# Token list by one-hot matmuls, projections beside the routing, causal masks by GpSimd selects: one transformer layer on one core

## The chip, the cores and the metric

The kernel runs on one core of one Trainium2 chip. The metric is the device time of one launch in microseconds (us); the time before the change is the median of three runs.

## What is computed

One layer on 4096 tokens of width 256: a layernorm, then causal attention with 16 heads of width 16 beside a mixture of 8 experts (top 2 of 8, capacity 1280, hidden width 1024), both added to the input. Cut to what matters:

```python
x = L0_attn_hidden_states                       # (1, 4096, 256)
xn = layernorm(x)
# attention, 16 heads of 16; heads 0, 1, 2 weight the keys of one third of the tokens by 1.6
q, k, v = split(xn @ c_attn_w + c_attn_b)
scores = where(causal, q @ k.T / 4, finfo.min)
attn = softmax(scores); attn[0:3] = renormalized(attn[0:3] * mult)
a = (attn @ v) @ c_proj_w + c_proj_b
# experts: for k in (0, 1)
eid, gate = top_k(softmax(xn @ router_w.T), 2)   # gates normalized over the two
pos = cumsum(one_hot(eid))[eid] - 1; keep = pos < C
buf[eid * C + pos] = xn * keep                   # the tokens of each expert, gathered
y = gelu(buf @ w1) @ w2
m = sum over k of y[slot] * gate * keep
out = x + a + m
```

## The kernel before, in words

The program has five stages, each a block in which every engine runs its own instruction list and waits on semaphores; all engines meet at a block's end. TensorE is PE, VectorE is DVE, ScalarE is ACT, GpSimd is POOL, and SyncE (SP) issues most transfers.

1. **Tokens** (to 64 us): layernorm of 8 chunks of 512 tokens (`xn_scratch`), their transposes (`xT_all`), the values `v_all`, the router's `logits`.
2. **Queries** (64 to 204 us, `stage_queries`). DVE first makes `scale4` from the norms that PE sums (`norms`), then the routing, a chain of small operations that each wait for the one before (`link`): one-hot rows of the two experts of each token, counts by PE (`count`, two matmuls), positions, slots (`slot_in`, `slot_out`), and for each of the 71 blocks of 128 slots its expert (`expert_of`). Then 8 chunks by 4 feature groups, 32 units, go through: two f32 matmuls of PE into `psQ`; ACT scales into `t_st` (L539) and casts to f16 (L544); DVE subtracts for the low part (L649); SP stores both parts, 256 KB, to `qk_scratch` (L489). ACT starts only when `expert_of` is there (`routed`). Each of four staging buffers must have landed before it is written again (`q_stored`). Beside this POOL writes the token numbers to `list_scratch` in DRAM: 64 indirect transfers of 128 numbers of 4 bytes each (L515), in groups of 8. SP also loads the expert weights `w2_sb`, 8 of 1 MB; the last four only when the chunks whose space they take are done.
3. **Experts** (to about 740 us). The list is read back (L709), transposed by PE (L803) and cast to `tokens` (L768); then POOL gathers the tokens of each block, and PE does both layers, 71 blocks in order.
4. **Attention** (to 2328 us, `stage_attend`). A head's causal half is walked in 36 quads `QUADS`: query tiles `qt` of 512 from 7 down to 0, and for each the key groups `b` of 512 from 0 to `qt`; `b == qt` is the diagonal quad. For a quad, PE makes four score pieces (`scores`, L1275, a ring of three banks `psS`), ACT takes their exponent into `probs` (L1205), and PE multiplies by the values (`products`, L1297) one quad later, after the third or fourth score piece of the next quad. A diagonal quad of `qt > 0` has three pieces, of 512, 384 and 256 + 128 columns. Between the score pieces PE makes score tiles of the next head or half (`tile`, L1255, ring of four banks `psM`), of which DVE takes row maxima (L1129), since the exponent needs them. On a diagonal the causal mask is added in PSUM by two small matmuls after each score piece (`add_mask`, L1242). After a query tile ends, ACT copies `psO` (L1212) and SP stores it (L1011, `o_scratch`). POOL, per head: fetches and sums the expert outputs of two token blocks (`side_sum`), copies the next values, and when the head's stores have landed, sums its four row groups in DRAM by accumulating transfers (`sum_groups`, L1360).
5. **Output** (to 2374 us): normalization, projection and the sum.

In the last head SP also prepares the output between its stores: it waits for the sums of heads 0 to 14 (`outputs_of`, L1035), loads and returns the denominators, then loads the numerators, and at u = 30 waits for the late half of the last head's sums. All of that and the stores stand in one queue, in order.

## Time and profile before

| | us |
|---|---|
| median of 3 runs | 2381.37 (2379.58 to 2385.98) |
| profiled execution, its own time | 2375.79 |
| its span from first to last instruction | 2374.0 |
| PE, DVE, ACT, POOL busy | 2097.7, 1557.3, 1323.2, 571.2 |
| mean granted TensorE clock | 0.942 |

The span is what the trace covers; the launch adds 1.79 us to it. Busy is the time in which an engine ran at least one instruction. A clock of 1.0 is 2.4 GHz, 0.5 is 1.2 GHz.

### The profile page before, as it was taken

The page shows a single profiled execution, that of the slowest core. Times are in us where ns is not written, and L with a number is a line of the kernel's source. Part 1 is how long each engine was busy: PE and PEld are TensorE (multiplying, and loading weights), DVE is VectorE, ACT ScalarE, POOL GpSimd, SP SyncE. Part 2 cuts the span into 40 slices and gives each one's busy share as a digit, 9 for nine tenths or more (in the row PEclk, how much of TensorE's full clock was granted, in tenths as well). Part 3 has the DMA queues.
Part 4 walks back from the last instruction along what each step waited for, and adds up shares of the span by engine and source line. Part 5 has one row for each costly group of instructions (what it writes and reads, how often), then busy time and mean ns, then how long its engine had stood idle before and what let it go on. Part 6 is the DMA issues. An engine that isn't in the chain of part 4 may idle for free. (4 is left out here: it accounts for less than half of the span.)

```text
span 2374.0 us, 54252 instructions
## 1 busy us (share of the span) xinstructions
PE 2097.7 (88%) x15763; PEld 1096.1 (46%) x15764; DVE 1557.3 (66%) x2893; ACT 1323.2 (56%) x2547; POOL 571.2 (24%) x746
## 2 busy tenths in 40 slices
PE   6574999999993999989989999889899999999985
PEld 5224999999993233333333333333333333333324
DVE  7521222222220998988988989889889898898703
ACT  1241111111110077877877878778778778787880
POOL 1372222222223001130220321311312213114121
PEclk9787999999996589999999999999999999999998
DMA  9593111111111002222221221222211212212244
GB/s 327 106 134 63 36 35 35 38 38 35 35 35 41 28 17 60 53 64 63 46 71 51 60 69 42 70 59 54 64 63 45 68 58 57 66 44 71 49 161 118
DMA packets 106228, 156.24 MB, mean 66 GB/s; under 512 B 20600, under 2 KB 60086, under 8 KB 105734
## 3 DMA queue, kind: packets, MB, share of 16 engines
q1 hardware_dynamic: 82758, 113.47, 16.4%
q0 software_dynamic: 18656, 35.31, 7.5%
q10 hardware_dynamic: 4576, 4.47, 0.5%
q8 instruction: 126, 2.06, 0.4%
q14 instruction: 112, 0.92, 0.1%
HBM read 92.70 MB, written 73.34 MB: 70 GB/s over the span
## 5 line engine op out<-in xcount | busy, mean ns | idle before, releaser
L1129 DVE TENSOR_REDUCE mxp<-psM 128x1 f32<-128x512 f32 (+2 forms) x2304 | 1311.0, 638 | 187.5 <-PE psM L1242 106.1
L1205 ACT ACTIVATE probs<-psS 128x512 f32<-128x512 f32 (+1 forms) x2192 | 1119.1, 598 | 375.9 <-PE psS L1275 351.1
L1275 PE MATMUL psS<-qa,ka 50*128 50x512 f16 (+3 forms) x2304 | 684.2, 373 | 83.6 <-ACT probs L1205 58.2
L1255 PE MATMUL psM<-ka,qa 48*128 48x512 f16 (+2 forms) x2304 | 681.8, 380 | 72.9 <-DMA ka<-qk_scratch 36.3
L1297 PE MATMUL psO<-probs,vh 128*32 128x512 f32 (+2 forms) x5056 | 594.3, 550 | 0.7 <-ACT probs L1205 0.7
L1275 PEld LDWEIGHTS psS<-qa,ka 50*128 50x128 f16 x2304 | 175.1, 94 | 539.4 <-ACT probs L1205 474.4
L1255 PEld LDWEIGHTS psM<-ka,qa 48*128 48x128 f16 x2304 | 190.5, 94 | 334.8 <-DVE mxp L1129 251.2
L823 PEld LDWEIGHTS psH<-xgT,w_now 128*128 128x128 f32 x2272 | 266.6, 193 | 3.6
L823 PE MATMUL psH<-xgT,w_now 128*128 128x128 f32 x2272 | 266.9, 276 | 0.0
L760 DVE COPY xgT<-psX 128x256 f32<-128x256 f32 x71 | 30.2, 425 | 351.1 <-PE psX L811 351.1
L1108 POOL COPY vh<-v_all 128x544 f32 x14 | 9.4, 669 | 800.5 <-PE psO L1297 800.5
L1297 PEld LDWEIGHTS psO<-probs,vh 128*32 128x32 f32 x5056 | 128.3, 109 | 138.1 <-issue 100.2
L734 POOL DMA_INDIRECT xg<-xn_scratch,gidx x71 | 126.1, 1776 | 62.9 <-POOL gidx L732 62.0
L1360 POOL DMA_DIRECT2D o_scratch<-o_scratch x102 | 86.0, 963 | 217.9 <-DMA o_scratch<-o_scratch 116.2
L1242 PE MATMUL psM<-maskS,identb 64*128 64x128 bf16 x1024 | 137.9, 224 | 0.0
L1242 PE MATMUL psS<-maskT,identb 64*128 64x128 bf16 (+3 forms) x1024 | 133.5, 225 | 0.0
L790 ACT COPY wv<-psY 128x256 f32<-128x256 f32 x71 | 26.4, 372 | 192.0 <-PE psY L834 192.0
L834 PE MATMUL psY<-w_sb,hT 128*128 x576 | 130.4, 379 | 0.7 <-ACT wv L790 0.7
L834 PE MATMUL psY<-w_sb,wqk 128*128 x560 | 126.7, 379 | 0.0
L753 DVE COPY w_now<-w_sb 128x2048 f32 x71 | 87.1, 1228 | 52.2 <-issue 47.1
L834 PEld LDWEIGHTS psY<-w_sb,hT 128*128 128x128 f32 x576 | 106.6, 190 | 14.1 <-issue 1.1
L834 PEld LDWEIGHTS psY<-w_sb,wqk 128*128 128x128 f32 x560 | 103.7, 190 | 12.6
(142 smaller groups left out, 1194.4 us busy)
## 6 DMA issues: line engine op xcount, KB each, us to landing
o_scratch<-oT SPq DMA_DIRECT2D x128, 256.0 KB, 3.9
w_sb<-w SPq DMA_DIRECT2D x16, 1024.0 KB, 9.7
o_scratch<-o_scratch POOLq DMA_DIRECT2D x45, 256.0 KB, 4.1
y_scratch<-wv SPq DMA_DIRECT2D x71, 128.0 KB, 1.7
qa<-qk_scratch SPq DMA_DIRECT2D x116, 64.0 KB
ka<-qk_scratch SPq DMA_DIRECT2D x116, 64.0 KB
w_sb<-x SPq DMA_DIRECT2D x8, 512.0 KB, 6.1
xn_scratch<-w_sb ACTq DMA_DIRECT2D x8, 512.0 KB, 7.2
```

The lines of the kernel that those rows point to most:

```text
L734: pool.indirect_dma_start(out=xg[j][:], out_offset=None, in_=xn_dram, in_offset=bass.IndirectOffsetOnAxis(ap=gidx[j][:, 0:1], axis=0), bou ...
L753: dve.tensor_copy(w1_now[j][:], w1_sb[:, :, bass.ds(expert, 1), :].rearrange("p k e f -> p k (e f)")).then_inc(w1_ready, 1)
L760: dve.tensor_copy(xgT[j][:], psX[:, 0:D].rearrange("p (k t) -> p k t", k=KD)).then_inc(xgT_ready, 1)
L823: ins = pe.matmul(psH[j][:, c, :], w1_now[j][:, k, c * P:(c + 1) * P], xgT[j][:, k, :], start=(k == 0), stop=(k == KD - 1))
L834: ins = pe.matmul(psY[j][:, 0:D], hT[j][:, k, :], w2_sb[:, bass.ds(expert, 1), k, :].rearrange("p e d -> p (e d)"), start=(k == 0), stop=( ...
L1129: dve.tensor_reduce(mxp[:, i, c:c + 1], psM[:, slot, 0:tile_width(tile)], AX, ALU.max).then_inc(m_done, 1)
L1205: act.activation(probs[u % 2][:, m, 0:w], psS[:, n % RING, 0:w], ACT.Exp).then_inc(exp_done, 1)
L1242: ins = pe.matmul(out_at, identb[a][half, :], mask[a][half, cols], start=False, stop=(a == 1), tile_position=(r, 0))
L1255: ins = pe.matmul(psM[:, slot, 0:w], qa[jg][rows, i * P:(i + 1) * P], ka[jg][rows, c * CH:c * CH + w], start=True, stop=not diagonal, tile ...
L1275: ins = pe.matmul(out_at[:, col:col + w], ka[j][rows, kb * P:(kb + 1) * P], qa[j][rows, (qt + 1) * CH - w:(qt + 1) * CH], start=True, stop ...
L1297: ins = pe.matmul(psO[32 * group:32 * group + 32, lo:hi], vh[j][:, 4 * b + kb, :], probs[u % 2][:, m, at:at + hi - lo], start=(b == 0), st ...
L1360: pool.dma_start(o_dram[bass.ds(h, 1), first:end, cols].rearrange("h r s -> (h r) s"), o_dram[bass.ds(h, 1), 32 * g + first:32 * g + end, ...
```

## The change

Three things change.

**The list.** The scatter through DRAM goes. DVE splits each slot into a block number and a lane, and for 8 parts of 8 token columns makes one-hot rows of the lane and of the block, the latter times the token number in two f16 halves; PE multiplies them, 16 matmuls of 71 columns a part, into `psB`, and DVE casts that to `tokens`. There is no read back, no transpose and no wait in the experts' stage.

**Projections beside the routing.** PE does chunk 0 before `count`, chunks 1 to 5 after it, then list parts 0 to 3, chunks 6 and 7, and list parts 4 to 7. ACT starts its units when `scale4` is ready. The subtraction of each unit moves from DVE to POOL.

**Masks by select.** On the 105 diagonal quads of `qt > 0` of heads 0 to 14 and on the 4 of `qt > 3` of head 15, the two mask matmuls after each score piece go. POOL instead waits for the quad's last exponent, sets the masked part of `probs` to zero by two selects (384 and 128 elements a partition), and PE's `products` of that quad wait for POOL. POOL's other work of a head is cut in pieces that stand between the selects; the three group sums of head h are now issued in head h + 1, after u = 4 and after the diagonals u = 7 and u = 14.

```diff
@@ stage_queries, GpSimd @@
-                    def scatter(i, j, first=False):
...
-                                pool.indirect_dma_start(out=list_dram, out_offset=bass.IndirectOffsetOnAxis(ap=sidx[j][:, k, b:b + 1], axis=0),
...
+                    with pool.Fori(0, NCH) as i:
+                        for fc, q, r in units:
+                            pool.wait_ge(s1_ready[q], START + 2 * i + r + 1)
+                            pool.tensor_tensor(s_st[fc][:, 1, :], t_st[q][:], s_st[fc][:, 0, :], ALU.subtract).then_inc(s2_ready[q], 1)
@@ stage_queries, ScalarE @@
-                    act.wait_ge(routed, START + 1)
-                    with act.Fori(0, NCH) as i:
...
+                    act.wait_ge(route, START + SCALE_LINKS + 2)
+                    split(0)
+                    act.wait_ge(gap_ready, START + 1)
+                    act.activation(e2[:], e2[:], ACT.Exp).then_inc(e2_ready, 1)
+                    with act.Fori(1, NCH) as i:
+                        split(i)
@@ stage_queries, VectorE @@
+                    for m in range(LIST_PARTS):
...
+                        if m >= 2:
+                            dve.wait_ge(list_taken, START + m - 1)
+                        dve.tensor_tensor(lane_now[m % 2], wide(con("lane").unsqueeze(1), SL), wide(pos[:, k, cols].unsqueeze(2), SL), ALU.is_equal)
+                        link(dve.tensor_tensor(lane, wide(con("block").unsqueeze(1), SB), wide(block_f[:, k, cols].unsqueeze(2), SB), ALU.is_equal))
+                        link(dve.tensor_tensor(offset, lane, wide(con("grid")[:, cols].unsqueeze(2), SB), ALU.mult))
+                        dve.tensor_scalar(lane, lane, con("tok")[:, 0:1], None, ALU.mult).then_inc(list_ready, 1)
@@ stage_queries, TensorE @@
+                    norms()
+                    project(0)
+                    count()
+                    with pe.Fori(1, NCH - 2) as i:
+                        project(i)
+                    for n in range(LIST_PARTS // 2):
+                        list_part(n)
+                    project(NCH - 2)
+                    project(NCH - 1)
+                    for n in range(LIST_PARTS // 2, LIST_PARTS):
+                        list_part(n)
@@ stage_attend, GpSimd @@
+                    def select(h, u):
+                        wait_apart(pool, "pool", exp_done, START + NU * h + first_unit[u + 1] + RING)
...
+                        for part in (probs[u % 2][:, 0:3, 0:P], probs[u % 2][:, 2:3, 2 * P:3 * P]):
+                            ins = pool.affine_select(out=part, in_=part, pattern=[[0, part.shape[1]], [1, P]], compare_op=ALU.is_ge,
+                                                     fill=0.0, base=0, channel_multiplier=-1)
+                        ins.then_inc(selected, 1)
...
+                            if u == 4 and begun:
+                                sum_stored(pool, o_stored, h - 1, 4)
+                                sum_group(pool, o_summed, h - 1, 1, slice(0, S))
+                            if b == qt == NCH - 1 and begun:
+                                sum_wait(pool, o_summed, h - 1, 1, slice(0, S))
+                                sum_group(pool, o_summed, h - 1, 2, slice(0, S))
+                                side_fetch(2 * h + 1)
...
+                            if b == qt == NCH - 2 and begun:
+                                sum_wait(pool, o_summed, h - 1, 2, slice(0, S))
+                                sum_group(pool, o_summed, h - 1, 3, slice(0, S))
@@ stage_attend, TensorE @@
+                        masked = b == qt and not selected_by_pool(h, u)
...
-                        if b == qt:
+                        if masked:
...
+                        if selected_by_pool(h, u):
+                            pe.wait_ge(selected, START + selects_before(h, u) + 1)
+                        else:
+                            pe.wait_ge(exp_done, START + NU * h + first_unit[u + 1] + RING)
```

What this moves on the engines is shown at three places. The first is TensorE in the stage of the queries; before, from the norms (`psB`) to the end of the projections (`psQ`), a loop over 8 chunks:

```order
L668 MATMUL psB<-ones,r_both 128x1 x8
L659 MATMUL psR<-onehot,cst 128x512
L660 MATMUL psR<-onehot,ones 128x512
L674 UNCONDITIONAL_BRANCH
L674 ISA
L679 ISA
L679 MATMUL psQ<-w_sb,wqk 128x512
L679 ISA
L679 MATMUL psQ<-w_sb,wqk 128x512 x3
L677 REGISTER_ALU
L679 MATMUL psQ<-w_sb,wqk 128x512 x4
```

The same place of the changed kernel, up to the first list matmuls (`psB` from `work` and a lane tile):

```order
L665 MATMUL psB<-ones,r_both 128x1 x8
L674 MATMUL psQ<-w_sb,wqk 128x512 x8
L656 MATMUL psR<-onehot,cst 128x512
L657 MATMUL psR<-onehot,ones 128x512
...
L690 COMPARE_AND_BRANCH
L684 MATMUL psB<-work,onehot 128x71 x16
L684 MATMUL psB<-work,lane_now 128x71 x16
L684 MATMUL psB<-work,onehot 128x71 x16
L684 MATMUL psB<-work,lane_now 128x71 x16
L674 MATMUL psQ<-w_sb,wqk 128x512 x16
L684 MATMUL psB<-work,onehot 128x71 x16
```

Eight projection matmuls now stand ahead of the two of the count, and the list's eight groups of 16 stand in two lots, after chunk 5 and after chunk 7.

The second is TensorE around one diagonal quad of head 0. Before, from its second score piece (384 columns) to its products:

```order
L1275 MATMUL psS<-qa0,ka0 128x384
L1242 MATMUL psS<-maskT0,identb0 128x128
L1242 MATMUL psS<-maskT1,identb1 128x128
L1255 MATMUL psM<-ka1,qa1 128x512 x2
L1275 MATMUL psS<-qa0,ka0 128x256
L1242 MATMUL psS<-maskT0,identb0 128x128
L1242 MATMUL psS<-maskT1,identb1 128x128
L1275 MATMUL psS<-qa0,ka0 128x128
L1242 MATMUL psS<-maskT0,identb0 128x128
L1242 MATMUL psS<-maskT1,identb1 128x128
L1297 MATMUL psO<-probs0,vh0 32x512 x4
```

The same of the changed kernel, and on to the diagonal's own products (320 columns and less), one quad later:

```order
L1325 MATMUL psS<-qa0,ka0 128x384
L1304 MATMUL psM<-ka1,qa1 128x512 x2
L1325 MATMUL psS<-qa0,ka0 128x256
L1325 MATMUL psS<-qa0,ka0 128x128
L1350 MATMUL psO<-probs1,vh0 32x512 x4
L1304 MATMUL psM<-ka1,qa1 128x512
L1325 MATMUL psS<-qa0,ka0 128x512
L1304 MATMUL psM<-ka1,qa1 128x512
L1325 MATMUL psS<-qa0,ka0 128x512
L1304 MATMUL psM<-ka1,qa1 128x512 x2
L1325 MATMUL psS<-qa0,ka0 128x512
L1350 MATMUL psO<-probs0,vh0 32x320 x2
```

The mask matmuls are gone and nothing else has moved; the products in the last row are those that now wait for POOL.

The third is GpSimd in the last head but for its start. Before, the three group sums of head 14 (`o_scratch`) all stand ahead of the first fetch of head 15 (`xr`):

```order
L1360 DMA o_scratch<-o_scratch 128x512
L1360 DMA o_scratch<-o_scratch 16x256
L1360 DMA o_scratch<-o_scratch 128x512
L1360 DMA o_scratch<-o_scratch 16x256
L1360 DMA o_scratch<-o_scratch 128x512
L1360 DMA o_scratch<-o_scratch 16x256
L1086 DMA xr<-x 128x256
```

In the changed kernel they stand between the selects of head 15, from after its first side sum on:

```order
L1118 TENSOR_TENSOR side<-yg0,yg1 128x256
L1415 DMA o_scratch<-o_scratch 128x512
L1415 DMA o_scratch<-o_scratch 16x256
L1128 AFFINE_SELECT probs1<-probs1 128x3x128
L1128 AFFINE_SELECT probs1<-probs1 128x128
L1415 DMA o_scratch<-o_scratch 128x512
L1415 DMA o_scratch<-o_scratch 16x256
...
L1128 AFFINE_SELECT probs0<-probs0 128x3x128
L1128 AFFINE_SELECT probs0<-probs0 128x128
L1415 DMA o_scratch<-o_scratch 128x512
L1415 DMA o_scratch<-o_scratch 16x256
```

The third group of head 14 now stands behind the select of the diagonal u = 14 of head 15; SP's waits in the last head are as they were.

## Rows read from the trace of the kernel before

**Rows 1.** Windows: us, busy of PE, PEld, DVE, ACT, POOL, clock, DMA share, GB/s.

```profile
64.00:204.00 140.00, 77.81 (x148) 32.22 (x148) 45.73 (x97) 43.90 (x66) 69.67 (x81) 0.77 0.76 121
835.00:2326.00 1491.00, 1361.94 (x11563) 500.65 (x11561) 1261.86 (x2341) 1168.53 (x2319) 324.27 (x482) 0.97 0.23 62
```

**Rows 2.** Waits of ACT from 64 to 204 us: total, times, longest.

```profile
ACT s_st L544 <- DMA qk_scratch<-s_st: 39.2, 13, 10.6
```

**Rows 3.** Windows of the token stage, of the scatter, and behind its last issue.

```profile
10.00:20.00 10.00, 8.41 (x32) 6.71 (x32) 6.23 (x24) 0.98 (x3) 1.04 (x1) 1.00 1.05 404
174.00:184.00 10.00, 1.98 (x4) 0.68 (x4) 0.69 (x1) 1.17 (x2) 7.25 (x10) 0.84 1.04 122
188.00:194.00 6.00, 2.88 (x4) 0.67 (x2) 1.39 (x2) 2.57 (x4) 0.00 (x0) 0.74 0.87 106
```

**Rows 4.** Timeline of the queries' stage: start, us, instruction, idle before and releaser.

```profile
69.11 0.16 DVE L563 TENSOR_TENSOR bound<-bqk 128x4 f32<-128x4 f32 x1 [3.68 <-PE psB L668]
94.52 0.78 ACT L539 ACTIVATE t_st<-psQ,bqk,scale 128x512 f32<-128x512 f32 x1 [17.52 <-DVE expert_of L639]
168.57 5.42 PE L679 MATMUL psQ<-w_sb,wqk 128*128 x12 [0.58 <-ACT t_st L539]
203.95 0.28 SPq L709 DMA_DIRECT2D listed_rows<-list_scratch  x1
207.71 0.19 POOL L732 COPY gidx<-tokens 128x1 int32<-128x1 int32 x1 [19.77 <-DVE tokens L768]
211.88 0.66 PE L811 MATMUL psX<-cst,xg 128*128 128x128 f32 x2 [4.50 <-issue]
```

**Rows 5.** Groups from 64 to 204 us: count, busy us, mean ns.

```profile
L539 ACT ACTIVATE t_st<-psQ,bqk,scale 128x512 f32<-128x512 f32 x32 | 24.8, 774 | 25.4 <-DVE expert_of L639 17.5 <-PE psQ L679 7.9
L544 ACT CAST s_st<-t_st 128x512 f16<-128x512 f32 x16 | 9.9, 618 | 39.4 <-DMA qk_scratch<-s_st 39.2
L561 DVE TENSOR_TENSOR r_both<-wqk 128x1024 f32<-128x1024 f32 x1 | 1.2, 1224 | 0.3 <-PEq L242 0.3
L636 DVE TENSOR_TENSOR r_both<-endb,cst 128x568 f32<-128x568 f32 x1 | 0.7, 744 | 0.0
```

**Rows 6.** Groups of POOL from 830 to 2320 us.

```profile
L1098 POOL TENSOR_SCALAR yg<-yg,ygate 128x256 f32<-128x256 f32 x62 | 57.4, 925 | 80.0 <-DMA yg<-y_scratch,yidx 73.8 <-POOL yg L1098 6.2
L1095 POOL TENSOR_TENSOR xr<-xr,bp 128x256 f32<-128x256 f32 x31 | 22.9, 740 | 1.2
L1088 POOL COPY yidx<-slot_in 128x1 int32 x54 | 11.0, 204 | 0.2
L1108 POOL COPY vh<-v_all 128x544 f32 x14 | 9.4, 669 | 800.5 <-PE psO L1297 800.5
```

**Rows 7.** Timeline at a diagonal quad of head 9: PE, then ACT.

```profile
1739.88 1.06 PE L1297 MATMUL psO<-probs,vh 128*32 128x512 f32 x8
1741.85 0.75 PE L1297 MATMUL psO<-probs,vh 128*32 128x320 f32 x12
...
1738.74 1.85 ACT L1205 ACTIVATE probs<-psS 128x512 f32<-128x512 f32 x4 [0.33 <-PE psS L1275]
1742.87 0.61 ACT L1212 COPY oT<-psO 128x512 f32<-128x512 f32 x1
```

**Rows 8.** Window of the four quads around it.

```profile
1735.00:1744.00 9.00, 8.75 (x75) 3.10 (x75) 8.73 (x15) 7.52 (x17) 0.00 (x0) 1.00 0.01 2
```

**Rows 9.** Timeline of the last head: SP, then POOL.

```profile
2256.23 0.99 SPq L1036 DMA_DIRECT2D den_rows<-o_scratch  x1
2270.20 1.61 SPq L1375 DMA_DIRECT2D v_all<-o_scratch  x2
2322.36 0.36 SPq L1386 DMA_DIRECT2D den_last<-o_scratch  x1
...
2246.58 1.66 POOL L1360 DMA_DIRECT2D o_scratch<-o_scratch  x2 [2.94 <-DMA o_scratch<-o_scratch]
2304.63 1.84 POOL L1360 DMA_DIRECT2D o_scratch<-o_scratch  x2 [28.64 <-DMA o_scratch<-oT]
```

More of the change, by code:

```diff
@@ L670, in norms, with project @@
                         ins.then_inc(normed_w, 1)
[L672 to L674 removed]
+                    def project(i):
                         for fc, q, r in units:
@@ L681, in _, with list_part @@
                             ins.then_inc(q_in_psum[q], 1)
+                    def list_part(n):
+                        pe.wait_ge(list_ready, START + n + 1)
+                        for b in range(LIST_COLS):
+                            for o in (0, 1):
+                                first, last = n == b == o == 0, (n, b, o) == (LIST_PARTS - 1, LIST_COLS - 1, 1)
+                                ins = pe.matmul(psB[:, 0:NB], lane_now[n % 2][:, b, :], at_block[:, n % 2, o, b, :], start=first, stop=last)
+                        ins.then_inc(listed if n == LIST_PARTS - 1 else list_taken, 1)
+                    norms()
[9 more added lines that the diff above has]
+                        list_part(n)
         def stage_experts():
```

175 lines of the change are left out of this document (84 added, 91 removed).

## The prediction

> **What bounds the kernel now.** I read the windows by stage first. Attention is the bulk: 1491 us, in which PE is busy 1362, DVE 1262 and ACT 1169 us; the stage of the queries takes 140 us and there no engine is busy more than 78, at a mean clock of 0.77 [rows 1]. So I asked the waits what that stage waits for. ACT stands 39.2 us before the cast into a staging buffer whose store has not landed [rows 2], and 17.5 us at the start for `expert_of` [rows 4]. The windows of the transfers say why the stores are late: while POOL scatters, the 16 DMA engines are fully taken (share 1.04) and move 122 GB/s; in the stage of the tokens a full share moves 404 GB/s in rows of the same 1 KB [rows 3]. What differs is the scatter, 64 transfers of 4-byte writes, and the destination, rows at a stride of 8 KB.
>
> In attention the timeline of a diagonal quad shows a tight chain. The diagonal's last exponent ends at 1738.74 + 1.85 = 1740.59, its products start at 1741.85, 1.26 us later, since PE has the products of the quad before (from 1739.88), score pieces and maxima tiles to do first; they end at 1742.60, and ACT, which needs them for the copy of the finished query tile, is free at 1742.87 [rows 7]. DVE is busy 8.73 of the 9.00 us around [rows 8]: here three engines are near their limit together.
>
> **The stage of the queries.** Before, the first unit's ACT work starts at 94.52 and the block ends just before SP's first issue of the next, 203.95 [rows 4].
>
> After, PE goes on with chunk 0 when the norms are done, 69.1 [rows 4]. A recorded matmul of a projection takes 5.42 / 12 = 0.45 us when the clock is full [rows 4], four of them are a unit, so 1.8 us a unit. ACT needs 0.77 + 0.62 and POOL's subtraction of 512 elements between one and two times its 256-element one, 0.74 to 1.48 us [rows 5, 6]: both below 1.8, so PE paces, if the stores land. Chunk 0: 7.2 us at full clock, 14 at half; the clock is low here, I take 11, to 80. Count: 2 matmuls, 2.5 us. Chunks 1 to 5: 20 x 1.8 = 36, to 118.5. DVE builds a list part from one operation of 1024 elements and three of 568, 1.22 + 3 x 0.74 = 3.5 us [rows 5], and may be two parts ahead. PE's 16 matmuls of 71 columns I estimate at 1.6 us from the 0.45 us of 512 columns in one of four f32 passes. Parts 0 to 3 find two parts ready, then wait for DVE: 1.6 + 3.5 + 3.5 + 1.6 = 10.2, to 129. Chunks 6 and 7: 14.4, to 143. Parts 4 to 7: 10.2 again, to 153.5, and in those 10 us the last units' ACT, POOL, store and the last 1 MB of `w2_sb` are hidden. DVE's routing ends 3 us later than before (ACT does the exponent of the gates only after chunk 0), which chunks 1 to 5 hide. The block ends at 153.5 instead of 203.95: **minus 50.4**. Then the list is not read back: from the block's end to the first gather's index took 207.71 - 203.95 = 3.76 us, of which some 0.3 stay: **minus 3.5**. PE's first turn at 211.88 comes 4.2 us behind that index [rows 4], as before. Together **minus 54**.
>
> This rests on the stores running at more than 122 GB/s. Their 8.4 MB and 4.2 MB of weights need 103 us at 122 GB/s and 31 us at 404. I take the fast side, since the token stage's stores do it. By the Trainium skill, "DMA: Bandwidth & Descriptors", Specifications, transfers under 512 bytes make the engine read, modify and write. That speaks for the scatter as the cause of the low rate; the low rate is in this trace, its cause is not.
>
> **Selects.** Let L be the time from a diagonal's last exponent to the start of its products, if POOL decides it. Products take 0.75, and ACT's copy starts at 1742.87, so L = 1742.87 - 0.75 - 1740.59 = 1.53 us costs nothing and gains nothing [rows 7]. Below it the boundary gets shorter, by at most what PE saves ahead, since the masks go: eight matmuls beside others, estimated 0.25 to 0.37 us. Above it ACT, then the next scores and everything behind are late by L - 1.53. Two selects have 512 elements together. POOL's copy costs 0.20 for one element and 0.67 for 544, 0.88 ns an element; its two-input add 2.1 ns; its multiply by a column 2.8 ns [rows 6], each with 0.2 us to start. I add 0.2 us for the two semaphores (its own dependent steps wait 6.2 us in 31, 0.2 each [rows 6]). L is 0.6 + 512 r: 1.05, 1.68 or 2.05 us. No row shows a select. It reads one input but also compares; I take the middle of copy and add, 1.5 ns, L = 1.37: a gain of 0.16 at each of 109 boundaries, of which DVE, idle 3% there [rows 8], lets perhaps half through: **minus 8**. Ends: minus 25 (copy; more than that DVE doesn't allow), plus 16 (add), plus 57 (multiply, 0.52 x 109).
>
> By the Trainium skill, "GPSIMD Engine Reference", Engine selection, one-input work runs roughly at line rate on GpSimd and two-input work at half of VectorE's speed. The rows agree for copy and add; the multiply row is slower than that rule.
>
> POOL is free for each select: the pieces between two selects sum to an estimated 8 to 14 us, and between the first diagonals lie seven quads of 2.4 us (not quite four fill the 9 us of [rows 8]).
>
> **The last head.** SP waits there for the sums of head 14 before it loads anything. Before, the third group was issued at 2246.58, and SP went on at 2256.23 to the first numerators at 2270.20, right behind the store that ends u = 14 [rows 9]. After, that group stands behind the select of u = 14: about 2271.5, 25 us later. It lands 5 us on, 2276.5; denominators out and back took up to 14 us, I take 11: numerators from 2287.5, 17 us late. Behind them in SP's queue stand the stores of the query tiles; SP had some 3 us of waiting between them. POOL's late sums of head 15 start when such a store has landed (2304.63), so 14 us later, and SP's wait for them ends at 2322.36 plus 12 or so [rows 9], since the loads that slowed them are over sooner. The last stores stand behind that wait, and the end of attention with them: **plus 12**, between 0 (SP's slack larger than I read) and 15.
>
> **Sum.** 2374 - 54 - 8 + 12 = 2324 of span, 2326 with the launch. The median of the runs is 5.6 us above the profiled execution's 2375.8, so **2331** against 2381.4.
>
> **Rivals.**
> - *Stores stay slow (0.13).* From 188 to 194 us no scatter is issued any more, and the share is still 0.87 for 106 GB/s [rows 3]: the stride could be the cause. At 122 GB/s the 12.6 MB last from 74 to 177 us, the block ends at 180: minus 27 instead of minus 54, 2358. Against it: scatters issued before 188 may still be landing.
> - *Selects slow, slower than before (0.12).* At the multiply's price L = 2.05, plus 57: 2381.4 - 54 + 57 + 12 = 2396. It decides from 109 x (L - 1.53) = 42, that is L = 1.92 us or 2.6 ns an element. For it: GpSimd's only one-input arithmetic here is that slow; and PE and ACT cannot catch up behind a late product, since both are near full.
> - *Selects fast and SP's delay hidden (0.13).* 2381.4 - 54 - 25 + 4 = 2306. The line-rate rule of the page named above says this of the selects.
> - *List or subtraction slower than its rows (0.07).* POOL and DVE work side by side in the queries' stage as never before; 1.5 times the list's 3.5 us a part adds 7 us twice: 2345.
>
> **How the numbers follow.** My forecast has 0.55. The range 2298 to 2372 leaves out the slow selects (0.12) and some of each tail. About 0.3% (7 us) is what a measurement here can tell from none. Faster by more than it: the forecast and all rivals but the slow selects and a part of two mishaps at once, 0.86; within, 0.04; slower, 0.10.
>
> **What would show it.** The experts' first gather index at about 154 us, POOL; DMA in the queries' stage well above 122 GB/s at full share, ACT's wait for stores near zero; list matmuls of PE in two lots of about 10 us. At diagonals a select pair of about 1.2 us, PE's products 1.2 to 1.5 us behind the last exponent. In the last head, SP's load of the denominators 20 us later into the head, and its last wait for POOL's sums ending later against the head's start. The forecast is wrong if the block of the queries ends after 165, or if L is above 1.9.

## The result and the profile after

The changed kernel takes 2337.67 us (median of four runs, 2334.64 to 2340.85) against 2381.35 (2379.58 to 2385.98): a ratio of 0.9821, 95% interval 0.9802 to 0.984, so 44 us faster. Forecast were 2331, in a range of 2298 to 2372. In a second series of runs it took 2339.49 against 2382.64, 0.9817 (0.979 to 0.9844). The profiled execution took 2337.55, its span is 2336.0 us, 38 less than before.

First the windows of the stage of the queries and of attention (us, busy of PE, PEld, DVE, ACT, POOL, clock, DMA share, GB/s), which answer to [rows 1].

```profile
64.00:154.00 90.00, 72.25 (x276) 36.34 (x276) 65.57 (x103) 47.11 (x67) 40.26 (x33) 0.85 0.58 187
80.00:116.00 36.00, 36.00 (x99) 15.96 (x97) 32.19 (x47) 28.29 (x42) 24.21 (x20) 1.00 0.61 197
781.00:2288.00 1507.00, 1369.07 (x10691) 451.35 (x10689) 1255.10 (x2341) 1171.37 (x2320) 412.69 (x700) 0.94 0.23 61
```

The stage of the queries lasts 90 us instead of 140; the DMA engines move 187 GB/s at a share of 0.58 where they moved 121 at 0.76. Attention is 1507 us long instead of 1491. So the gain is all in the first of the two and the second lost 16. The timeline of the stage (TensorE, then GpSimd) shows the order of work, and answers to [rows 4].

```profile
69.15 10.15 PE L674 MATMUL psQ<-w_sb,wqk 128*128 128x512 f32 x16
80.85 34.64 PE L674 MATMUL psQ<-w_sb,wqk 128*128 x80
115.33 0.69 PE L684 MATMUL psB<-work,onehot 128*128 128x71 f16 x16
118.08 0.70 PE L684 MATMUL psB<-work,lane_now 128*128 128x71 f16 x16 [2.06 <-DVE work L638]
122.03 1.14 PE L684 MATMUL psB<-work,onehot 128*128 128x71 f16 x16 [3.24 <-DVE work L638]
125.96 15.92 PE L674 MATMUL psQ<-w_sb,wqk 128*128 128x512 f32 x32
149.79 1.14 PE L684 MATMUL psB<-work,lane_now 128*128 128x71 f16 x16 [1.93 <-DVE work L638]
157.44 0.69 PE L816 MATMUL psX<-cst,xg 128*128 128x128 f32 x2 [6.52 <-DMA xg<-xn_scratch,gidx]
...
152.92 0.19 POOL L742 COPY gidx<-tokens 128x1 int32<-128x1 int32 x1 [7.97 <-issue]
```

Chunk 0 runs beside the routing, chunks 1 to 5 follow in 34.6 us without a gap, the first list part finds VectorE ahead and the next three wait for it (2.06, 3.24 and, not shown, 1.84 us); of the last four, two find it ahead and two wait. The experts' first turn comes at 157.44 instead of 211.88, **54.4 us** earlier.

The waits of ScalarE in this stage, 64 to 154 us (total, times, longest), stand against [rows 2]: 39.2 us before the cast have become 1.9.

```profile
ACT t_st L514 <- PE psQ L674: 33.9, 20, 14.8
ACT s_st L519 <- DMA qk_scratch<-s_st: 1.9, 2, 1.1
```

The diagonal quad of head 9 again (ScalarE, GpSimd, TensorE), as in [rows 7].

```profile
1687.42 1.85 ACT L1254 ACTIVATE probs<-psS 128x512 f32<-128x512 f32 x4 [0.33 <-PE psS L1325]
...
1689.44 0.77 POOL L1128 TENSOR_SCALAR_AFFINE_SELECT probs<-probs 128x384 f32<-128x384 f32 x2 [10.81 <-ACT probs L1254]
...
1690.40 0.75 PE L1350 MATMUL psO<-probs,vh 128*32 128x320 f32 x12
```

The last exponential ends at 1687.42 + 1.85 = 1689.27, the pair of selects lasts 0.77, the products start 1.13 us behind the exponential: sooner than with the masks on TensorE (1.26). By form, from 781 to 2180 us (count, busy, mean ns), the two selects are:

```profile
L1128 POOL TENSOR_SCALAR_AFFINE_SELECT probs<-probs 128x384 f32<-128x384 f32 x105 | 54.6, 520 | 887.8 <-ACT probs L1254 887.8
L1128 POOL TENSOR_SCALAR_AFFINE_SELECT probs<-probs 128x128 f32<-128x128 f32 x105 | 30.3, 289 | 0.0
```

(520 - 289) / 256 is 0.90 ns an element. That is near the copy of [rows 6], whose rows give (669 - 204) / 543 = 0.86 ns (the prediction read 0.88 from them), and far from the 1.5 ns assumed.

To see where attention spends its time I took from the trace the start of ScalarE's first exponential of each of the 36 quads of each head, and added up each quad's length over heads 0 to 14. The last head is taken by itself, from its first exponential (called X) to the end of the span.

| us, profiled executions | before | changed | changed, second profile |
|---|---|---|---|
| heads 0 to 14 | 1396.8 | 1399.8 | 1398.9 |
| diagonal quads (7,7) to (1,1) | 259.3 | 234.2 | 234.1 |
| first quads of tiles 6 and 5 | 78.3 | 85.1 | 85.0 |
| last quad (0,0) and first three of a head | 222.7 | 244.5 | 243.8 |
| X to the end of the span | 142.2 | 155.4 | 160.6 |

The diagonals became 25 us shorter as a whole. Of these, 7 are lost at once in the quads behind the first two diagonals: VectorE is busy for the whole of those two diagonals, before and after, and for 91 to 92% of the quads behind them. Another 22 are lost at the borders of heads. Heads 0 to 14 gained nothing. The last head lost 13 to 18.

SyncE's queue and then GpSimd's sums in the last head (X is 2180.6), against [rows 9] (X is 2231.7):

```profile
2220.80 0.98 SPq L1052 DMA_DIRECT2D den_rows<-o_scratch  x1
2282.67 0.37 SPq L1452 DMA_DIRECT2D den_last<-o_scratch  x1
2287.81 0.34 SPq L1027 DMA_DIRECT2D o_scratch<-oT  x1
...
2216.41 1.84 POOL L1415 DMA_DIRECT2D o_scratch<-o_scratch  x2
2264.93 1.74 POOL L1415 DMA_DIRECT2D o_scratch<-o_scratch  x2 [12.75 <-DMA o_scratch<-oT]
```

The third group of sums of head 14 goes out at X + 35.8 (before X + 14.9), `den_rows` is loaded at X + 40.2 (X + 24.5), the last `den_last` at X + 102.1 (X + 90.7). But a second thing happened there that the forecast did not have, the clock of TensorE:

```profile
2180.00:2218.00 38.00, 32.01 (x233) 8.54 (x230) 13.85 (x27) 33.10 (x67) 16.52 (x27) 1.00 0.23 55
2218.00:2220.00 2.00, 1.41 (x10) 0.29 (x9) 0.00 (x0) 2.00 (x5) 1.70 (x3) 0.71 0.99 129
2220.00:2260.00 40.00, 37.14 (x152) 5.98 (x144) 3.35 (x1) 23.43 (x48) 4.14 (x8) 0.50 0.42 144
```

From 38 us into the head the granted clock is 0.50 (1.2 instead of 2.4 GHz), and it stays there until about X + 102; a quad takes 3.7 us instead of 2.39. Two delays overlap, and the experiments have to part them.

### The profile page after: what moved, and what is told of

Its sections match the earlier page's. It is cut to its first block and busy times, and to the rows that moved or that the text cites. A ratio compares the mean times of both kernels' runs of the same rounds, so it can differ in the third digit from the quotient of the medians.

```text
span 2336.0 us, 53120 instructions
## 1 busy us (share of the span) xinstructions
PE 2101.1 (90%) x15018; PEld 1052.6 (45%) x15019; DVE 1569.7 (67%) x2896; ACT 1327.4 (57%) x2547; POOL 632.2 (27%) x915
## 5 line engine op out<-in xcount | busy, mean ns | idle before, releaser
L1325 PE MATMUL psS<-qa,ka 50*128 50x512 f16 (+3 forms) x2304 | 672.9, 383 | 94.0 <-ACT probs L1254 66.0
L1350 PE MATMUL psO<-probs,vh 128*32 128x512 f32 (+2 forms) x5056 | 614.5, 568 | 1.2 <-ACT probs L1254 0.7
L1325 PEld LDWEIGHTS psS<-qa,ka 50*128 50x128 f16 x2304 | 166.8, 95 | 585.0 <-ACT probs L1254 507.7
L1128 POOL TENSOR_SCALAR_AFFINE_SELECT probs<-probs 128x384 f32<-128x384 f32 x218 | 83.5, 404 | 929.8 <-ACT probs L1254 929.8
L792 ACT ACTIVATE hT<-psH 128x1024 f32<-128x1024 f32 x36 | 36.8, 1023 | 121.4 <-PE psH L828 121.4
```

The lines of the kernel that those rows point to most:

```text
L1128: ins = pool.affine_select(out=part, in_=part, pattern=[[0, part.shape[1]], [1, P]], compare_op=ALU.is_ge, fill=0.0, base=0, channel_multi ...
L1325: ins = pe.matmul(out_at[:, col:col + w], ka[j][rows, kb * P:(kb + 1) * P], qa[j][rows, (qt + 1) * CH - w:(qt + 1) * CH], start=True, stop ...
L1350: ins = pe.matmul(psO[32 * group:32 * group + 32, lo:hi], vh[j][:, 4 * b + kb, :], probs[u % 2][:, m, at:at + hi - lo], start=(b == 0), st ...
```

## The experiments

Each was timed beside the kernel before, on the same chip. Kernels that were not timed together are compared by their ratios to it.

| kernel | us | ratio (95%) | heads 0 to 14 | X to end |
|---|---|---|---|---|
| new queries' stage, old attention | 2322.86 | 0.9758 (0.9727 to 0.9789) | 1399.8 | 142.3 |
| changed, masks on TensorE | 2343.85 | 0.9838 (0.9815 to 0.9861) | 1417.2 | 155.4 |
| changed, masks in last head alone | 2335.30 | 0.9807 (0.978 to 0.9835) | 1395.7 | 153.4 |
| changed, sums of head 14 early | 2337.06 | 0.9811 (0.9785 to 0.9837) | 1392.0 | 163.4 |
| changed once more | 2339.49 | 0.9817 (0.979 to 0.9844) | 1398.9 | 160.6 |
| changed, fetch at quad 3 | 2338.61 | 0.981 (0.9785 to 0.9835) | 1401.7 | 160.3 |
| changed, old order in last head | 2324.35 | 0.9749 (0.9722 to 0.9776) | 1395.5 | 153.5 |
| before, no scatter | 2333.44 | 0.9791 (0.9757 to 0.9825) | 1399.0 | 143.5 |
| old order in last head, four oT | 2279.55 | 0.9581 (0.9549 to 0.9614) | 1352.5 | 142.2 |
| new queries' stage, old attention, four oT | 2290.62 | 0.9611 (0.9583 to 0.9639) | 1360.9 | 153.9 |
| changed, every select twice | 2366.56 | 0.9921 (0.9896 to 0.9947) | 1425.0 | 161.8 |
| masks, old order in last head, four oT | 2288.43 | 0.9604 (0.9565 to 0.9643) | 1362.4 | 142.4 |

The last two columns are of one profiled execution each, and such a figure scatters: the five kernels whose heads 0 to 14 are those of the changed kernel (changed, once more, masks in last head alone, sums early, old order in last head) give 1392.0 to 1399.8 for these heads. The sum over the diagonal quads scatters much less, 234.0 to 234.2 in these five.

### The queries' stage alone

The attention of before (its GpSimd block and `add_mask` in every diagonal) under the new stage:

```diff
-    return b == qt and qt > 0 and not (isinstance(h, int) and h == H - 1 and qt < NCH // 2)
+    return False
...
-    passes(pool, step)
+    heads(pool, step)
```

> The changed kernel's queries' stage (list by one-hot matmuls, GpSimd's subtraction) with the attention of the kernel before, its masks on TensorE and GpSimd's work in whole blocks. In the trace of the changed kernel the first TensorE turn of the experts comes 54.4 us earlier than before. Theory A, that this is kept to the end: the kernel before minus 54, about 2327 us, which is 11 us faster than the changed kernel, so that the attention's part of the change costs 11 to 15 us instead of saving 8. Rival, that part of the 54 us is given back by something that the later experts or head 0 were covering before: 2335 or more.

Theory A. 0.9758 is 58 us less than before, its profile 53 less in span (2321.1 against 2374.0). The 54 us of the stage are kept to the end, and the attention's part of the change costs 14 us net: 0.9817 to 0.9821 against 0.9758.

### The scatter

```diff
-    for k in range(TOPK):
-        for b in range(GROUP):
-            pool.indirect_dma_start(out=list_dram, out_offset=bass.IndirectOffsetOnAxis(ap=sidx[j][:, k, b:b + 1], axis=0),
-                                    in_=stok[j][:, b:b + 1], in_offset=None, ...).then_inc(listed[j], 16)
```

> The kernel before with the 64 indirect scatters of the token list left out (GpSimd's copies of indices and tokens stay), so that the list in memory stays zero and every slot takes token 0: the output is not the reference's, the work of all stages behind is the same in size. Theory F1 of the prediction, that the scatters made the stores of the projections slow: ScalarE's waits for those stores (39.2 us of them) go, a chunk takes about 7 us as in the changed kernel, and the experts' first TensorE turn comes 45 to 54 us earlier, about 2330. Rival F2, that the stores are slow by themselves and were hidden in the changed kernel by standing beside the routing: less than 10 us earlier, above 2370.

The first turn of the experts came at 166.5 us, 45.4 before the old 211.88. Windows and ScalarE's waits of this kernel:

```profile
94.00:154.00 60.00, 54.38 (x120) 23.68 (x120) 25.31 (x39) 44.39 (x64) 3.79 (x16) 0.93 0.59 188
120.00:150.00 30.00, 30.00 (x72) 13.26 (x71) 12.46 (x18) 24.40 (x36) 0.00 (x0) 1.00 0.72 227
```

```profile
ACT t_st L529 <- DVE expert_of L629: 17.5, 1, 17.5
ACT s_st L534 <- DMA qk_scratch<-s_st: 1.1, 3, 0.6
```

The same stores, at the same stride, move 227 GB/s in a window where TensorE is never idle. F1 holds, and the rival of slow stores is out: the 64 scatters of 4-byte writes made all other transfers slow [rows 3]. Of the 54 us, 45 are theirs; the other 9 I put down to the projection of chunk 0 beside the routing and the list that isn't read back, less the list matmuls, which no run took apart. By the Trainium skill, "DMA: Bandwidth & Descriptors", Specifications, transfers under 512 bytes are read, modified and written; this fits what the removal shows, though no run here told it from another cost of small writes.

### Masks on TensorE, GpSimd's pieces kept

```diff
     for u in range(NQ):
-        if selected_by_pool(h, u):
+        if pool_due(h, u):
             select(h, u)
...
     wait_apart(pool, "pool", exp_done, START + NU * h + first_unit[u + 1] + RING)
+    if not selected_by_pool(h, u):
+        return
```

`selected_by_pool` is false everywhere and `pool_due` is its old rule.

> The changed kernel, with the causal mask of every score tile added by TensorE as before; GpSimd still waits at each diagonal quad as it does now and runs its pieces (fetches, sums, copy) at the same places, but selects nothing. Theory B1, that the 25 us which the shorter diagonal quads save in heads 0 to 14 are given back at the borders of heads because of the saving itself (VectorE's maxima and the stores of oT set the pace of a head, so a quicker diagonal only waits later): within 4 us of the changed kernel, 2334 to 2342. Theory B2, that GpSimd's pieces at a head's start cost 22 us at the borders by themselves: the diagonals lose their 25 us and the borders stay slow, about 2362.

2343.85 lies between the two, nearer B1, but the trace has B2's picture: the diagonals are back at 257.6 us and the borders (last quad and first three) are as long as in the changed kernel, 245.3 us, where the queries' stage alone had 227.6. So in this trace the longer borders are there without any shorter diagonal: they come with GpSimd's pieces, which speaks against B1's reason for them. ScalarE's copies out of PSUM wait longer for stores too. Here are those waits in the kernel with the queries' stage alone and in this one, over heads 0 to 14 (total, times, longest):

```profile
ACT oT L1228 <- DMA o_scratch<-oT: 27.7, 9, 3.8
ACT oT L1267 <- DMA o_scratch<-oT: 34.3, 9, 4.7
```

The size is less sure than the place. The profiled execution (2354.1) was 10 us above the median, so that its 17 us of longer borders overstate. By the ratios this kernel lies 19 us above the one with the queries' stage alone, and the last head accounts for 13 of them, as follows; some 6 are left for the pieces in heads 0 to 14.

The last head is clearer. Its load of `den_rows` came at 2237.61, X + 40.4, the clock stayed at 1.0 for the 33 us behind that, and yet X to the end was 155.4 us instead of 142.2:

```profile
2236.00:2269.00 33.00, 27.53 (x214) 8.45 (x213) 3.35 (x1) 27.93 (x57) 3.26 (x4) 1.00 0.41 132
```

Behind X + 74, with ScalarE's copies already late, the clock fell here too; but `den_last` was loaded at 2299.42, X + 102.2, the same as in the changed kernel (X + 102.1), where the clock had been low since X + 38. So SyncE's late queue sets that point, and is worth about **13 us**.

### Masks in the last head alone

> The changed kernel, with TensorE's masks in the last head alone (GpSimd waits and runs its pieces at the same places). In the profiled run of the changed kernel the granted clock of TensorE stood at 0.50 from 2220 us to the end of the last head, right behind a select, and its quads took 3.7 us instead of 2.39. Theory C1, that the clock falls because the last head's TensorE work is thinner without the mask matmuls: here the clock stays near 1.0 to the end of the head as before; the time falls only by what the clock alone costs, 0 to 3 us, if SyncE's queue sets the end of the head, and by 12 us if the clock sets it. Theory C2, that the fall of the clock has nothing to do with the masks: the same picture as in the changed kernel or, with it or without it, the same time within 3 us.

The edit is the one above for head 15 only. The clock fell at the same place, 38 us into the head:

```profile
2214.00:2250.00 36.00, 34.10 (x152) 6.80 (x144) 3.35 (x1) 20.57 (x41) 2.95 (x4) 0.50 0.41 137
```

C2: the last head's masks do not decide it, as far as one execution of each tells. Up to there TensorE's work in this head is that of the kernel above, in which the clock held until X + 74.

### The sums of head 14 early

```diff
+    if u == 4 and g is None:
+        for m in (2, 3):
+            sum_wait(pool, o_summed, h - 1, m - 1, slice(0, S))
+            sum_group(pool, o_summed, h - 1, m, slice(0, S))
```

> The changed kernel, with the three groups of sums of head 14 all issued in the last head's quad 4, ahead of the select of quad 7, instead of one each at quads 4, 7 and 14; so the load of den_rows, which SyncE's queue waits with, can go at about 25 us into the last head instead of 40. Theory D1, that SyncE's queue sets the end of the last head and the late sums are the 12 us lost there: 2326 us, 12 less than the changed kernel. Theory D2, that the slow clock of the last head sets its end whatever the queue does: 2335 to 2338, since the last exponential ends only 2 us ahead of the last store. The select of quad 7 comes 2 to 4 us late once in either.

The load of `den_rows` went at 2200.83, X + 27.7, as meant, but nothing was won. The select of quad 7 came 3.4 us late, TensorE stood, and right behind it the clock went:

```profile
2192.00:2195.00 3.00, 0.46 (x3) 0.00 (x0) 0.18 (x1) 1.57 (x3) 1.60 (x4) 1.00 0.10 7
2195.00:2197.00 2.00, 1.15 (x12) 0.74 (x12) 0.00 (x0) 0.00 (x0) 1.73 (x6) 0.56 0.90 132
2200.00:2286.00 86.00, 80.17 (x373) 15.97 (x369) 3.61 (x2) 52.45 (x105) 12.42 (x18) 0.55 0.38 121
```

The head ended with its last exponential at X + 113.4, 28 us later than at full clock. D2 in this execution; my repair had brought a wait of its own with it.

### The changed kernel once more, and the fetch at quad 3

> The changed kernel once more, unaltered, so that the other three of this call stand beside it on one chip: 2338 us, a ratio of 0.982 to the kernel before. For the last head, where its first profile shows the granted clock at 0.50 from 38 us into the head: if the heads with selects bring this about, it is there again; if it is chance of one execution, the clock stays at 1.0 and the time from the last head's start to the end of the span falls from 155 to about 142 plus the 13 us that SyncE's late queue costs alone, that is, stays at 155.

0.9817, and the clock fell again, at 23 us into the head. Over the runs of this kernel it matters little: three with a mean clock of 0.926 or 0.927 have spans of 2335.6 to 2344.8, three with 0.937 to 0.939 have 2333.8 to 2338.4, some 3 us apart in the mean. While SyncE's queue is late, most of the slow quads' time hides behind it.

```diff
-    if u == 0:
+    if u == 3:
         side_fetch(2 * h)
-    if u == 3:
+    if u == 6:
         side_finish(2 * h)
```

> The changed kernel, with GpSimd's fetch of the first token tile of a head (one load of x and two indirect gathers) at quad 3 instead of quad 0, and its sums of that tile at quad 6 instead of 3. Theory E1, that the border of a pair of heads, where the loop goes back and TensorE and ScalarE stand still without a releaser in the trace (3.7 and 6.6 us at one border), is made longer by these DMAs, issued just then: most of the 17 us that the pieces cost at the borders comes back, 2321 to 2328. Theory E2, that the sums of the head before (quads 4, 7 and 14) or the border itself are the cause: 2334 to 2342, and the borders of heads in the trace stay as they are.

No difference (0.981), heads 0 to 14 in 1401.7 us. But this does not decide for E2, because the edit did not move the fetch. GpSimd waits for nothing between the places u = 0 and u = 3 of a head: it comes from the select of u = 34 of the head before and issues the fetch at once, in either kernel. Here is the load of `xr` that opens the fetch for head 4: in the changed kernel (the head's first exponential is at 1149.53), in this one (1149.26) and in the kernel with the queries' stage alone (1149.71).

```profile
1146.78 0.64 POOL L1100 DMA_DIRECT2D xr<-x  x1
1146.51 0.63 POOL L1100 DMA_DIRECT2D xr<-x  x1
1152.43 0.62 POOL L1102 DMA_DIRECT2D xr<-x  x1
```

Both kernels with pieces issue it 2.75 us ahead of the head; the old attention issues it 2.72 us behind. Only the sums of the fetched tile moved, by 12 us, and those are not what the borders wait for. Whether the early fetch lengthens them stays open.

### The old order in the last head

```diff
+    if g is None:
+        sum_groups(pool, o_stored, o_summed, h - 1, 4, slice(0, S))
+        for n in (2 * h, 2 * h + 1):
+            side_fetch(n)
+            side_finish(n)
+        return
```

with TensorE's masks in that head, so that no quad waits for GpSimd.

> The changed kernel in heads 0 to 14; in the last head TensorE's masks and GpSimd's work in the order of before (all sums of head 14 first, without a wait for an exponential, then both token tiles). It takes away the late sums, and unlike the kernel that had them ahead of the select of quad 7 it makes no quad wait for GpSimd. Theory D1 (SyncE's queue sets the end of the last head): 142 us from the head's start to the end instead of 155, that is 2325. Theory D2 (the clock falls about 38 us into the head whatever stands in it, and 20 slow quads set the end): 2334 to 2338, with the load of den_rows at 25 us but the last exponential still 103 to 106 us after the head's start.

2324.35 against 2339.49 on the same chip: **15 us** less. The load of `den_rows` stands at X + 24.5 again. D1, and the clock is an addition to it: in the profiled execution, the slowest of the six, it fell at X + 38 and the span is 2329.0 at a mean clock of 0.933; the other five have 0.941 to 0.946 and spans of 2317.3 to 2327.2. So with SyncE's queue in time a fallen clock costs up to 12 us, and with the queue late some 3.

This kernel and the one with the queries' stage alone share the old order in the last head and differ in heads 0 to 14 only. Their ratios are 0.9749 and 0.9758, with intervals that overlap widely: selects and pieces together are worth some 2 us there with two buffers, where minus 8 was forecast.

### Four buffers oT

```diff
-    oT = [sb(f"oT{q}", [P, CH], scope=scope) for q in range(2)]
+    oT = [sb(f"oT{q}", [P, CH], scope=scope) for q in range(4)]
...
-    act.wait_ge(o_stored[qt % 2], START + 16 * (NCH // 2 * h + (NCH - 1 - qt) // 2))
+    act.wait_ge(o_stored[qt % 4], START + 16 * (NCH // 4 * h + (NCH - 1 - qt) // 4))
```

and the same in SyncE's store and GpSimd's wait for the stores.

> The kernel that had the changed kernel's heads 0 to 14 and GpSimd's old order in the last head (ratio 0.9749 to before), with four buffers oT for the finished tiles instead of two, so that ScalarE's copy out of PSUM never waits for the store of the tile but one before it. Theory G1, that the time which the shorter diagonals do not bring at the end is lost at the heads' borders, where the short tiles end one behind the other and these copies wait for stores (39.8 us over heads 0 to 14 in the changed kernel, 28.8 before): 20 to 40 us faster, 2285 to 2305. Theory G2, that the border is set by the loop's turn and by what stands first in a head, and the copies' waits only stand beside that: less than 8 us faster, 2317 to 2325.

> The changed kernel's queries' stage with the attention of before (ratio 0.9758), with four buffers oT instead of two. Theory G1: 15 to 30 us faster than with two, 2293 to 2308, and if the selects' saving of 25 us on the diagonals was only held up by the stores, then this kernel stays 10 to 25 us behind the one with selects and four buffers. Theory G2: within 8 us of the kernel with two buffers, 2315 to 2325, and no difference to the one with selects and four buffers beyond 5 us.

2279.55 us, 0.9581: G1's direction and 5 us below its range, 40 us below the same kernel with two buffers by the ratios, and the **fastest of all**, 57 us below the changed kernel by the ratios. The other, 2290.62, is also just below its range (2293 to 2308), 35 us by the ratios below its twin with two buffers. Here is one border in the changed kernel, ScalarE's rows:

```profile
1148.51 0.61 ACT L1261 COPY oT<-psO 128x512 f32<-128x512 f32 x1
1149.03 2.16 ACT L1254 ACTIVATE probs<-psS 128x512 f32<-128x512 f32 x4
1155.50 0.59 ACT L1261 COPY oT<-psO 128x512 f32<-128x512 f32 x1 [4.30 <-DMA o_scratch<-oT]
```

and with four buffers:

```profile
1137.73 0.60 ACT L1267 COPY oT<-psO 128x512 f32<-128x512 f32 x1
1138.25 2.16 ACT L1260 ACTIVATE probs<-psS 128x512 f32<-128x512 f32 x4
1140.66 0.59 ACT L1267 COPY oT<-psO 128x512 f32<-128x512 f32 x1 [0.25 <-PE psO L1356]
```

The last tiles of a head end 2 and 1 quads apart; the copy of the last one stood for 4.30 us until a store had landed, and the next exponentials and TensorE's scores stood behind it. Over heads 0 to 14 the copies' waits for stores are 39.8 us (36.5 in its second profile, 28.8 before, 27.7 in the kernel with the old attention), and with four buffers none is left. The first three quads of a head go from 169.7 us over the 15 heads (two buffers, old order in the last head) to 122.2. The waits in front of the copies had been a floor under attention in the kernel before as well. What is left with four buffers stands where the loop over pairs of heads goes back: there the last quad and the first three last 15.4 to 18.3 us in the fastest kernel, at the borders between 10.2.

With that floor gone heads 0 to 14 take 1352.5 us against 1360.9 with the old attention, in time 2279.55 against 2290.62. The intervals of the two ratios overlap (0.9549 to 0.9614 and 0.9583 to 0.9639).

### Selects against masks with four buffers

> The fastest kernel so far (selects and GpSimd's pieces in heads 0 to 14, the old order in the last head, four buffers oT; ratio 0.9581) with TensorE's masks in place of the selects; GpSimd still waits at each diagonal and runs its pieces where it did. With the stores out of the way it parts what the selects give from what the pieces cost. Its neighbours' heads 0 to 14 took 1352.5 us (selects and pieces) and 1360.9 us (masks and whole blocks). Theory J1, that the pieces cost nothing and the selects' net gain is 8 us: 1361 us for these heads, a ratio near 0.961 to 0.962. Theory J2, that the selects' net gain is 16 or more (28 on the diagonals less 7 in the first quads behind them) and the pieces cost the rest: 1368 to 1375 us for these heads, a ratio of 0.965 to 0.968.

J1: 1362.4 us, and a ratio of 0.9604. With four buffers the pieces cost 1.5 us in the traces against whole blocks (1362.4 to 1360.9), which is within the scatter of profiles; so what they cost with two hangs on the waits for stores. The selects give 10 us in the traces (1362.4 to 1352.5): 24 less on the diagonals (257.7 to 234.0), 7 more in the first quads of tiles 6 and 5, 5 more at the borders (189.4 to 194.3), 2 more elsewhere. In the ratios it is 0.9604 to 0.9581, 5 us, with intervals that overlap. The gain on the diagonals repeats in every profile; that 5 to 10 us of it are left in the time is likely and not proved, as single profiles of the same heads lay up to 8 us apart with two buffers.

### Every select twice

```diff
+    for part, spare in (...):
+        pool.affine_select(out=spare[:], in_=part, pattern=[[0, part.shape[1]], [1, P]], ...)
     for part in (probs[u % 2][:, 0:3, 0:P], probs[u % 2][:, 2:3, 2 * P:3 * P]):
```

> The changed kernel with every pair of selects preceded by a second pair of the same size that writes into a tile nobody reads: 0.77 us more from the last exponential of a diagonal quad to its release, 109 times, the rest unaltered. It measures the slope behind the prediction's neutral point (a delay of 1.53 us is worth as much as the mask matmuls; the changed kernel stands at about 0.95). Theory H1, that the neutral point is right and the saving at 0.95 is held down to 0.23 us a quad by VectorE: the saving goes and 0.19 us a quad is lost beyond it, 25 + 21 = 46 us more than the changed kernel, 2384. Theory H2, every microsecond of delay is on the path: 109 x 0.77 = 84 us more, 2422. Theory H3, that the delay is hidden by what TensorE and VectorE have queued: under 15 us more.

0.9921 against 0.9817 to 0.9821: 24 us more, between H1 (46) and H3 (15). Waits from 779 to 2204 us in this kernel:

```profile
ACT oT L1265 <- PE psO L1354: 28.0, 74, 0.5
PE psO L1354 <- POOL probs L1132: 23.4, 45, 0.6
```

Doubling adds 81 us of select (105 x 0.77) to these heads, and they get 26 us longer, 0.25 us a diagonal. ScalarE's copy now waits for the products 74 times: the mechanism of the prediction's neutral point, past it. The diagonals themselves stay at 234.0 us, and the loss stands in the first quads of tiles 4, 3 and 2 behind them (134.2 us instead of 108.7).

## Why the prediction was nearly right, step by step

- **Queries' stage, -54.** Right to the microsecond (54.4), and kept to the end. Inside it terms missed by a few us and cancelled: chunks 1 to 5 ended at 115.5 instead of 118.5, chunks 6 and 7 took 15.9 us instead of 14.4, and the last list part ended at 150.9 instead of 153.5. The routing ended 12 us later than before, not 3, so that one list part and not two was ready behind chunk 5; chunks 1 to 5 covered nearly all of that, which was some luck. The cause given for the slow stores, the scatter, is now shown (45 of the 54).
- **Stores stay slow, list slower (rivals).** The first is out by the kernel without a scatter. Of the second the condition came for the first two parts, which took VectorE 5.9 and 5.6 us instead of 3.5 while GpSimd subtracted beside it, but not its price: the first was built behind chunks 1 to 5, and the later parts took 3.1 to 4.3, so that the first lot lasted 10.6 us on TensorE where 10.2 was forecast.
- **The selects' price.** L was 1.13 us, not 1.37: a select costs about what a copy does, 0.90 ns an element. The case "selects fast" had the true price, and its minus 25 is what the diagonals gained (25.1).
- **The selects' gain, -8 in heads 0 to 14.** This is the step that failed: +2 to +3 in the two profiles of the changed kernel, and 2 us of gain by the ratios of the two kernels that differ in these heads alone. "DVE lets half through" was roughly so: at the measured L its rule gives at most 0.25 to 0.37 us a diagonal, 26 to 39 in all, and 25 came, of which 7 were given back at once. What the working put at nothing, without a reason, are the heads' borders and GpSimd's pieces there: it looked at one diagonal in the middle of a head, and asked only whether GpSimd is free for each select. At the borders the copies into two buffers waited for stores (28.8 us before, which [rows 7] do not show). With the pieces they waited longer, and the borders grew by 17 us in the traces against the same stage with the old attention, with the masks kept (245.3 against 227.6 us) as with the selects (244.5). So in the traces the pieces and not the shorter diagonals made them longer. Through which of their transfers is not shown, and the timed runs put the pieces nearer 6 us than 17. With four buffers the attention's change is worth 8 us in the traces, the number forecast, but by other terms: 28 on the diagonals, less 7 in the quads behind, 9 at the borders and 3 elsewhere. That agreement is luck.
- **Select slow from 1.92 us (rival).** Not reached. Doubled selects (L about 1.90) confirm the direction; the loss is 26 us for 81 us of selects. That alone does not give the slope beyond 1.53, since about half of the added delay lies below it.
- **Last head, +12.** Right in mechanism: `den_rows` at X + 40.2 was forecast as X + 45, den_last 11.4 us later against the head's start was forecast as 12. It is worth 13 us in the profile in which the clock held longest, and 15 in the timed runs of the kernel that undoes it.
- **Not foreseen:** the fall of the clock in the last head, mostly hidden behind that queue in the changed kernel.

The sum then is -54 + 3 + 13 = -38, the 38 us between the spans (2374.0 and 2336.0). The forecast of -50 was 12 off in span; the median of the runs is 6.7 above the forecast, as it happens, because the runs of before lay above their profile by 5.6 and those of the changed kernel do not.

## What to carry to other kernels

A change that saves time inside a period can lose it at the period's border, above all when it also moves another engine's work there. Before pricing such an edit, list the waits for buffers at the borders too (here 28.8 us of copies waiting for stores in the kernel before): two more buffers were worth 40 us, five times what the selects were forecast to bring. When GpSimd's work is cut into pieces paced by another engine, look for what is queued behind its last piece; here it was SyncE's queue, and undoing the change in that one head gave 15 us back. And after moving an instruction in the program, look in the trace whether it moved: between two places without a wait it runs at the same time as before.

## What the runs showed of the hardware

- A select of GpSimd costs about what its copy does: 289 ns for 128 elements, 520 for 384, so 0.90 ns an element against 0.86. By the Trainium skill, "GPSIMD Engine Reference", Engine selection, one-input work runs roughly at line rate there; the trace agrees.
- Beside GpSimd's subtraction in the routing, short operations of VectorE took about as long as it did. Rows of the changed kernel, VectorE and then GpSimd:

```profile
94.68 1.09 DVE L606 TENSOR_SCALAR keep<-pos 128x64 f32<-128x64 f32 x1
98.92 1.23 DVE L613 TENSOR_TENSOR pos<-pos,keep 128x64 f32<-128x64 f32 x1
...
94.57 1.16 POOL L504 TENSOR_TENSOR r_both<-t_st,r_both 128x512 f16<-128x512 f32 x1 [0.56 <-ACT r_both L519]
98.91 1.16 POOL L504 TENSOR_TENSOR s_st<-t_st,s_st 128x512 f16<-128x512 f32 x1 [1.47 <-ACT s_st L519]
```

and the first of them in the kernel before, where GpSimd was idle:

```profile
L623 DVE TENSOR_SCALAR keep<-pos 128x64 f32<-128x64 f32 x1 | 0.2, 195 | 0.0
```

  0.195 us became 1.09. The routing's end, `expert_of`, moved from 94 to 106 us by this and by the later exponent, unseen in the time since chunks 1 to 5 covered it. The Trainium skill, "GPSIMD Engine Reference", Specifications, says that GpSimd shares its SBUF interfaces with VectorE, and names two-port modes and two SBUF inputs as the cases of contention. The second VectorE row has two inputs and fits; the first has one, and no row tells its mode. The stretching was not tried by itself.
- The clock in the last head, where VectorE has no maxima left and TensorE little besides the scores and products, is not settled. It fell in the profiles of all kernels with selects and two buffers, at 20 to 39 us into the head; it held in the fastest kernel, which has the selects as well, up to its last exponential. It fell at X + 74 in two kernels that add their masks on TensorE (masks with pieces, and the kernel before without its scatter). And in a third of that kind it fell at X + 23, and came back after some 40 us:

```profile
2168.00:2206.00 38.00, 35.84 (x152) 6.50 (x144) 3.35 (x1) 20.73 (x42) 10.84 (x16) 0.50 0.31 103
2210.00:2240.00 30.00, 25.41 (x216) 9.02 (x213) 0.00 (x0) 25.08 (x52) 4.32 (x6) 1.00 0.55 183
```

  (new queries' stage, old attention, four oT; X is 2141.2). A select that came 3.4 us late was followed by a fall at once. In the other profiles of these kernels the fall came 0.2 to 1.5 us behind the end of a short stand of TensorE, of 0.59 to 1.08 us, at X + 20 to 22, X + 38 or X + 74; but the stands of 0.59 us are there in kernels in which the clock held as well. What decides it there stays open.
